# Order of VectorE's steps in two scans, and four weight buffers in an expert stage

**Trace summary.** One profiled execution on the slowest core, in us unless ns is written; L12 is line 12 of the kernel. 1 busy time (PEld: TensorE's weight loads), 2 busy tenths in 40 slices (PEclk: granted clock), 3 DMA queues, 4 the chain that ended last, 5 costly groups with the idle time before them and its releaser, 6 DMA issues. The chain is left out here.

```text
span 4770.1 us, 74623 instructions
## 1 busy us (share of the span) xinstructions
PE 3732.6 (78%) x21846; PEld 3162.2 (66%) x21848; DVE 2752.2 (58%) x5335; ACT 1769.7 (37%) x3219; POOL 2151.2 (45%) x1945
## 2 busy tenths in 40 slices
PE   6677730299999999999654399999977758888888
PEld 5676730288888888888543277777766636767676
DVE  6989970133333333333377577777744447777776
ACT  4555520123223233232111355555522234545453
POOL 4555527433333343342386244555435424444443
PEclk8888865699999999999855699999988979999998
DMA  4333314211111111110186122221134411111111
GB/s 130 115 114 114 119 48 152 93 57 48 35 60 46 36 60 44 45 52 26 60 249 197 51 63 64 64 68 60 54 101 138 145 62 50 52 51 50 48 48 33
DMA packets 256074, 369.92 MB, mean 78 GB/s; under 512 B 27632, under 2 KB 198384, under 8 KB 255680
## 3 DMA queue, kind: packets, MB, share of 16 engines
q1 hardware_dynamic: 235792, 313.30, 20.9%
q0 software_dynamic: 18432, 50.36, 3.5%
q10 hardware_dynamic: 1584, 3.15, 0.2%
HBM read 204.76 MB, written 161.94 MB: 77 GB/s over the span
## 5 line engine op out<-in xcount | busy, mean ns | idle before, releaser
L975 POOL TENSOR_TENSOR m_ht_lo<-m_act,m_ht_hi 128x492 fp32r<-128x492 f32 x320 | 399.7, 1249 | 904.8 <-DVE m_ht_hi L927 904.8
L1012 ACT ACTIVATE m_gate<-m_pG,m_gate_bias 128x492 f32<-128x492 f32 x320 | 215.2, 673 | 974.0 <-PE m_pG L1055 955.3
L933 DVE SCALAR_TENSOR_TENSOR m_prod<-m_pH,m_cols,m_gate 128x492 f32<-128x492 f32 x320 | 233.5, 730 | 581.5 <-ACT m_gate L1012 460.5
L1070 PE MATMUL m_pO<-m_w_hi,m_ht_hi 128*123 128x256 f32 x1280 | 369.8, 289 | 48.7 <-POOL m_ht_lo L975 47.1
L1070 PE MATMUL m_pO<-m_w_hi,m_ht_lo 128*123 128x256 f32 x1280 | 359.3, 281 | 0.0
L1070 PE MATMUL m_pO<-m_w_lo,m_ht_hi 128*123 128x256 f32 x1280 | 358.7, 280 | 0.0
L1751 POOL TENSOR_TENSOR mb_seg_hi<-mb_da_hi,mb_upto 128x1024 fp32r<-128x1024 f32 x64 | 121.0, 1891 | 390.5 <-DVE mb_yz L1857 346.2
L1751 POOL TENSOR_TENSOR mf_seg_hi<-mf_da_hi,mf_upto 128x1024 fp32r<-128x1024 f32 x64 | 121.0, 1890 | 360.0 <-DVE mf_yz L1857 318.0
L1070 PEld LDWEIGHTS m_pO<-m_w_hi,m_ht_hi 128*123 128x123 f32 x1280 | 235.1, 184 | 65.6 <-POOL m_ht_lo L975 63.5
L1055 PE MATMUL m_pG<-m_xt_lo,m_w_hi 128*128 128x492 f32 x640 | 251.3, 393 | 0.0
L1055 PE MATMUL m_pH<-m_xt_lo,m_w_hi 128*128 128x492 f32 x640 | 251.0, 392 | 0.0
(11 more groups left out here) (430 smaller groups left out, 12175.9 us busy)
## 6 DMA issues: line engine op xcount, KB each, us to landing
m_raw<-in_w_experts SPq DMA_DIRECT2D x32, 768.0 KB, 5.0
dram_buf<-zeros SPq DMA_DIRECT2D x32, 615.0 KB
m_x_in<-dram_buf SPq DMA_DIRECT2D x40, 492.0 KB
dram_out<-m_out SPq DMA_DIRECT2D x40, 492.0 KB
dram_xt<-c_xt SPq DMA_DIRECT2D x64, 256.0 KB, 2.7
mf_xt<-dram_xt SPq DMA_DIRECT2D x64, 256.0 KB
mb_xt<-dram_xt SPq DMA_DIRECT2D x64, 256.0 KB
dram_buf<-zeros SPq DMA_DIRECT2D x32, 320.0 KB
```

What stands on the lines that cost most here:

```text
L933: v.scalar_tensor_tensor(out=prod[hc % 2][:], in0=pH[hc % 2][:], scalar=cols[:, 0, bass.ds(e, 1), hc:hc + 1].rearrange("p o c -> p (o c)") ...
L975: p.tensor_tensor(ht[1][:, hc, :], act_f[hc % 2][:], ht[0][:, hc, :].bitcast(F32), ALU.subtract).then_inc(h_low.sem, 1)
L1012: a.activation(gate[hc % 2][:], pG[hc % 2][:], ACT.Identity, bias=gate_bias[u][:, hc:hc + 1]).then_inc(gated.sem, 1)
L1070: last = t_.matmul(pO[half][0:GP, t, :], ht[a][:, hc, sub * GP:(sub + 1) * GP], pj(b, u, hc), start=(n == 0), stop=(n == 3 * HC - 1))
```

**Starting point.**

| | before |
|---|---|
| time, median of 3 runs | 4768.13 us |
| the profiled execution's own time | 4771.77 us |
| its span in the profile | 4770.1 us |
| PE busy (TensorE) | 3732.6 us, 78% |
| DVE busy (VectorE) | 2752.2 us, 58% |
| POOL busy (GpSimd) | 2151.2 us, 45% |
| ACT busy (ScalarE) | 1769.7 us, 37% |
| granted clock of TensorE, mean | 0.887 |
| PE busy in 2600:3400, forward scan | 653.19 us of 800 |
| PE busy in 3600:3700, experts | 73.58 us of 100 |
| PE busy in 3900:4700, backward scan | 709.25 us of 800 |
| PE idle ahead of L2041 in 4000:4600 for mb_yt_lo of L1874 | 50.0 us |

**Task.**

```python
def _mamba2(x, in_w, conv_w, conv_b, dt_bias, A_log, Dp, norm_w, out_w):
    zxbcdt = x @ in_w.T
    z, xBC = zxbcdt[..., :D_INNER], zxbcdt[..., D_INNER:D_INNER + CONV_DIM]
    dt = jax.nn.softplus(zxbcdt[..., D_INNER + CONV_DIM:] + dt_bias)
    xBC = jax.nn.silu(_dconv(xBC, conv_w, conv_b))          # 4 taps
    ...
    y = _ssd(dt, A, xh, Bm, Cm) + Dp[None, None, :, None] * xh
    y = y.reshape(Bsz, L, D_INNER) * jax.nn.silu(z)
    y = y * jax.lax.rsqrt(jnp.mean(y * y, -1, keepdims=True) + EPS) * norm_w
    return y @ out_w.T

# experts: E = 32, C = ceil(1.25 * 8192 / 32) = 320 rows each
g = jnp.einsum('ech,ehf->ecf', buf, w_gate)
u = jnp.einsum('ech,ehf->ecf', buf, w_up)
y = jnp.einsum('ecf,efh->ech', jax.nn.silu(g) * u, w_down)
out_tok = y.reshape(E * C, H)[jnp.clip(slot, 0, E * C - 1)]
out_tok = jnp.where(accepted[:, None], out_tok * gate[:, None], 0.0)
```

**Patch.** In the scans' VectorE list the mean square and the remainder of the turned y (`low_part`) come first, ahead of the output sum (`add_out`). In the backward scan the sum with the gathered rows (`add_expert`) runs at lag 12 instead of 13 and behind `mixes` instead of at the head. The residual rows are read at lag 11 instead of 12. In the expert stage the raw weights have four buffers instead of two and a stage of their own in SyncE's list.

```diff
--- before.py
+++ after.py
@@ -1300,8 +1300,8 @@
         sem = lambda n: env.sem("m1_" + n)
         two = lambda n, s, d=F32: [sb(f"{n}{i}", s, d) for i in range(2)]
         NS = len(SUBS)
-        raw = two("raw", [P, 3, KD, D])
-        four = lambda n, s, d: [sb(f"{n}{i}", s, d) for i in range(4)]
+        four = lambda n, s, d=F32: [sb(f"{n}{i}", s, d) for i in range(4)]
+        raw = four("raw", [P, 3, KD, D])
         w = [four("w_hi", [P, 3, KD, D], F32R), four("w_lo", [P, 3, KD, D], F32R)]
         x_in = two("x_in", [P, NS, D])
         xt = [two("xt_hi", [P, KD, CAP1], F32R), two("xt_lo", [P, KD, CAP1], F32R)]
@@ -1311,7 +1311,7 @@
         pA = [ps(f"pA{k}", [P, CAP1]) for k in range(KD)]
         pG = [ps(f"pG{k}", [P, CAP1]) for k in range(KD)]; pU = [ps(f"pU{k}", [P, CAP1]) for k in range(KD)]
         pO = [ps("pO0", [P, 2, D]), ps("pO1", [P, 1, D])]
-        w_loaded = [sem(f"w_loaded{i}") for i in range(2)]; x_loaded = [sem(f"x_loaded{i}") for i in range(2)]
+        w_loaded = [sem(f"w_loaded{i}") for i in range(4)]; x_loaded = [sem(f"x_loaded{i}") for i in range(2)]
         stored = [sem(f"stored{i}") for i in range(2)]
         w_high = Steps(sem("w_high"), 1); w_low = Steps(sem("w_low"), 1)
         turned = Steps(sem("turned"), 2); x_high = Steps(sem("x_high"), 2); x_low = Steps(sem("x_low"), 2)
@@ -1321,12 +1321,14 @@
         with nc.Block() as block:
             @block.sync
             def _(sp):
-                def load(it):
+                def load_weights(it):
                     e = it.g if isinstance(it.g, int) else sp.snap(it.g)
+                    sp.wait_ge(w_low.sem, w_low.at(it.g - 4))
+                    Carrier.carry(sp)
+                    sp.dma_start(raw[it.lane][:], weights[bass.ds(e, 1)].rearrange("o w (k p) f -> p (o w) k f", p=P)).then_inc(w_loaded[it.lane], 16)
+
+                def load_rows(it):
                     row = at_row(sp, it, CAP1)
-                    sp.wait_ge(w_low.sem, w_low.at(it.g - 2))
-                    Carrier.carry(sp)
-                    sp.dma_start(raw[it.s][:], weights[bass.ds(e, 1)].rearrange("o w (k p) f -> p (o w) k f", p=P)).then_inc(w_loaded[it.s], 16)
                     sp.wait_ge(turned.sem, turned.at(it.g - 2))
                     Carrier.carry(sp)
                     for n, (at, m) in enumerate(SUBS):
@@ -1339,7 +1341,7 @@
                     for n, (at, m) in enumerate(SUBS):
                         sp.dma_start(out_buf[bass.ds(row + at, m), :], out[it.s][0:m, n, :]).then_inc(stored[it.s], 16)
 
-                pipelined(sp, 4, E1, 4, (3, store), (0, load))
+                pipelined(sp, 4, E1, 4, (0, load_weights), (1, load_rows), (3, store))
                 for s in range(2):
                     sp.wait_ge(stored[s], 16 * NS * E1 // 2)
 
@@ -1348,9 +1350,9 @@
                 v = nc.vector
 
                 def weights_high(it):
-                    dve.wait_ge(w_loaded[it.s], it.q * 16 + 16)
+                    dve.wait_ge(w_loaded[it.lane], it.turn * 16 + 16)
                     dve.wait_ge(down.sem, down.at(it.g - 4))
-                    v.tensor_copy(w[0][it.lane][:], raw[it.s][:]).then_inc(w_high.sem, 1)
+                    v.tensor_copy(w[0][it.lane][:], raw[it.lane][:]).then_inc(w_high.sem, 1)
 
                 def lows(it):
                     for k in range(KD):
@@ -1378,7 +1380,7 @@
 
                 def split(it):
                     pool.wait_ge(w_high.sem, w_high.at(it.g))
-                    p.tensor_tensor(w[1][it.lane][:], raw[it.s][:], w[0][it.lane][:].bitcast(F32), ALU.subtract).then_inc(w_low.sem, 1)
+                    p.tensor_tensor(w[1][it.lane][:], raw[it.lane][:], w[0][it.lane][:].bitcast(F32), ALU.subtract).then_inc(w_low.sem, 1)
 
                 def hidden(it):
                     for k in range(KD):
@@ -1729,7 +1731,7 @@
                     sp.dma_start(row_in[it.b][:], send_from[bass.ds(row, P), :]).then_inc(fetched[it.b], 16)
 
                 fetches = [(8, fetch)] if scatter else []
-                pipelined(sp, DEPTH, NT, 8, (13, store), (12, reload), *fetches, (0, load))
+                pipelined(sp, DEPTH, NT, 8, (13, store), (11, reload), *fetches, (0, load))
                 for s in range(2):
                     sp.wait_ge(stored[s], 16 * NT // 2)
                 if scatter:
@@ -1892,11 +1894,11 @@
                         dve.wait_ge(stored[it.s], it.q * 16)
                     v.scalar_tensor_tensor(out=out[it.s][:], in0=pO, scalar=rstd[it.s][:], in1=sum_e[it.s][:] if pick else res[it.s][:], op0=ALU.mult, op1=ALU.add).then_inc(summed.sem, 1)
 
-                experts = [(13, add_expert)] if pick else []
+                experts = [(12, add_expert)] if pick else []
                 for stage in (conved, tok, b_kept, y_first, y_sum, y_gated, renewed, ms_dve, y_low, summed, expert):
                     stage.open(dve)
-                pipelined(dve, DEPTH, NT, 8, *experts, (13, add_out), (12, mean_square), (12, low_part), (11, from_state), (10, steps), (10, mixes),
-                          (11, outputs), (11, gated), (6, first_chunk), (11, new_state), (6, second_chunk))
+                pipelined(dve, DEPTH, NT, 8, (12, mean_square), (12, low_part), (13, add_out), (11, from_state), (10, steps), (10, mixes),
+                          *experts, (11, outputs), (11, gated), (6, first_chunk), (11, new_state), (6, second_chunk))
 
             @block.scalar
             def _(act):
```

**Estimate beforehand.** TensorE was taken as the busiest engine, so gains had to come from its idle time: 4768 - 32 (backward scan) - 5 (forward scan) - 20 (experts) = 4711 us. Predicted 4710 us, range 4660 to 4752.

**Outcome.** Faster: a run takes 2.4% less time than it did.

| | before | after |
|---|---|---|
| time, median | 4765.79 us (4 runs) | 4654.59 us (4 runs, 4648.02 to 4659.46) |
| ratio | 1 | 0.9764 (95% interval 0.9745 to 0.9783) |
| span in the profile | 4770.1 us | 4657.8 us |
| PE busy | 3732.6 us | 3690.8 us |
| DVE busy | 2752.2 us | 2652.6 us |

The change is 111.2 us faster.

A forecast was written before the change was run, and what follows sets the result against it.

The forecast's parts named there:

- Backward scan, idle time: Backward scan: remainder first ends 1.55 us sooner in odd tiles; net 0.95 us in 32 odd tiles, 30 us, perhaps 35.
- A delay of 0.6 us in VectorE's later steps from the two moved sums: Backward scan, even tiles: both sums, formerly in idle time, delay later steps, taps included; the next odd tile pays.
- The forecast that it would be shorter beside an idle GpSimd: Backward scan: the expert sum, moved behind the mix where GpSimd is idle, should be shorter; no size given.
- Forward scan: Forward scan: 0.35 us gained in an odd tile, about 0.2 lost in the even one; 5 us.
- Experts: Expert stage: VectorE's 110.8 us wait for weights goes, mostly off the path; 20 of TensorE's 51.4 us low-part wait gained.
- The other side: Backward scan: moved sums cost 1.3 us in each of 64 tiles against 50 won, experts nothing: about 4800 us; slower 0.05.

**Why the prediction was wrong.**

The prediction had the right sign and a gain of 57 us; 111 us were measured. The main cause of the measured outcome is that the expert sum (VectorE's sum with the rows that GpSimd gathers) left its place beside a product of GpSimd for a place where VectorE waits anyway, and, second, that the experts' weights came early; with both TensorE got back part of its clock. In the backward scan, moving the expert sum alone took 62.5 us off the kernel (4700.48 against 4762.99 us), all that the whole change gives that scan. In the experts, earlier weights alone took 41.2 us off (4721.82 against 4762.99 us). The product of the two ratios, 0.9909 and 0.9865, is 0.9775, inside the interval of the whole change (0.9745 to 0.9783). Of the 57 us forecast 32 were for the backward scan, 5 for the forward scan and 20 for the experts; measured were 64.8, 4.6 and 47.1 us, with 4.2 us lost outside these phases.

- **No term for the clock: the step that failed.** The prediction summed TensorE's waits and priced its work as fixed, so it put what the clock gives back at nothing, without a reason. For the same 56 tiles of the backward scan TensorE's busy time fell by 31.7 us (660.0 to 628.3) as the granted clock rose from 0.94 to 1.00. With no reordering at all and five useless products in every second tile's wait, the clock rose to 1.00 too and the kernel took 4727.88 instead of 4762.99 us. So about half of what that scan gained shows as faster products and not as shorter waits. The experts' busy time fell by another 15.5 us at 0.95 instead of 0.90. The mean granted clock of the kernel before, 0.887, stood beside its times, and the prediction did not ask what the missing part cost.
- **Backward scan, idle time: the size was right, the cause was not.** Forecast were 30 to 35 us from the earlier place of the remainder (the low part of the turned y, for which TensorE's transposes wait), and TensorE's idle time fell by 28.3 us. But with the remainder first and the expert sum right behind it the kernel gained only 14 us; TensorE then waited 16.5 us for the output sum, and the clock got to 0.97 only. With only the expert sum moved it gained 62.5 us, and the backward scan took 747.2 us against 749.9 with both. So the agreement in size is luck.
- **A delay of 0.6 us in VectorE's later steps from the two moved sums: wrong for the expert sum.** Behind the mix VectorE had waited 0.73 us per tile for TensorE's scan products (40.9 us in 56 tiles). The expert sum, 0.48 us once GpSimd is idle, fits into that wait, of which 0.3 us is left over all 56 tiles in the kernel after. The prediction had no such wait for it. It is that place, and not only the shorter time, that pays: shortened to 0.48 us but kept next to the output sum, it left those waits as they were (43.8 us). The forecast that it would be shorter beside an idle GpSimd held: 1314 ns became 478.
- **Forward scan: right.** 5 us forecast, 4.6 us measured. In six kernels with the old order there the phase took 746.2 to 749.3 us, in the two with the remainder first 743.9 and 744.5, so the effect is 2 to 5 us.
- **Experts: 20 us forecast, 47.1 us measured.** The wait for weights did go (110.8 us, then none), and TensorE's wait for the rows' low part halved, from 51.4 to 25.8 us, as forecast in kind. That is 25.6 us against the 20 counted; the rest is the 15.5 us of shorter products named above and other waits. What the prediction did not price is what a late VectorE pulls in. Late weights set GpSimd's 3.5 us product beside VectorE's casts of the hidden values, which took 1.09 us each on average instead of 0.32. With that product cut to a third and the weights just as late the stage took 301.3 us, against 343.9 before and 296.8 after, at a clock of 0.97. What made the weights late was their load's place in SyncE's queue: with two buffers as before, and only the loads of weights and rows put ahead of the store, the stage took 269.7 us.
- **The other side.** A slower kernel would have needed the moved sums to hold up the taps. They did not: the expert sum lies in a wait, and with the output sum behind the remainder VectorE's wait for the turned tokens fell from 53.2 to 36.1 us, while TensorE waited only 6.8 us for the first part of y.

How much of the experts' gain is the clock by itself was not tried. Nor was it tried whether the expert sum needs its earlier step in the pipeline (lag 12) or only its place.

**What to carry to other kernels.**

Read the granted clock of the stretch next to the busy time: where it is below 1.00, a removed wait can pay twice, once as the wait and once as faster work behind it. An instruction whose mean is far above that of another with the same shape (1314 ns beside 484) may hide a wait; look at what the neighbouring engine runs at that moment, and move it to a place where its own engine waits anyway. Before adding buffers for a late load, look at what stands ahead of it in the queue: one swapped pair in SyncE's list, with two buffers, took 74 us off the expert stage, where the four buffers, with the rows' load left as late as it was, took 47.

**What the runs showed of the hardware.**

Useless products in a wait made the kernel faster: 141 more products in a window of 56 tiles, and the window fell from 740 to 705 us at a clock of 1.00 instead of 0.94. In the kernel before the clock went to half (0.50, the lower of its two levels, 1.2 GHz) towards the end of a wait of TensorE of 2.60 us that ended at 4308.78, and stayed there for about 10 us; there are eight such stretches in the 740 us of the backward scan from 3955 to 4695, and none from 3905 to 4585 in the kernel after. Three windows of 4 us around one such place, in the columns as above:

```profile
4302.00:4306.00 4.00, 4.00 (x27) 3.50 (x25) 3.90 (x6) 1.94 (x5) 2.74 (x2) 1.00 0.26 66
4306.00:4310.00 4.00, 1.40 (x7) 0.93 (x5) 2.44 (x4) 1.69 (x4) 2.38 (x4) 0.80 0.14 39
4310.00:4314.00 4.00, 4.00 (x19) 3.77 (x18) 2.91 (x5) 0.00 (x0) 0.40 (x1) 0.50 0.22 59
```

Of two casts of VectorE from SBUF to SBUF, 0.32 us each alone, the first took 2.98 us when GpSimd's subtraction of 3.43 us had begun 0.63 us before it, and the second, behind the subtraction, 0.31 us. The taps, whose results and one input lie in PSUM, took 754 ns on average before and after, though GpSimd's products run beside many of them.
